# A one-core graph network on Trainium2: last layer and all-nodes gates as deeper pipelines, blend summed on GpSimd, finer look-up table

## The edit

The last layer runs further ahead: five gathers before the first group instead of three, normalisation four groups ahead, weighting two; mean, maxima, gathered rows and the rows to be updated get pairs of buffers in XD (freed by reading those rows back from DRAM), the sums scan stands ahead of the scaling, and the turned result is added one group later, so that a group's writes are waited for two groups later. ACT normalises after the tanh, and its sigmoid table is loaded ahead by name. In the all-nodes stage centre, variance and turning run two to five units ahead, the eight tiles Y and pairs of n and blend tiles stand in XD, POOL adds n and z(h - n), and four transposes turn the sum back, one unit later. The look-up uses the source's low 8 bits in two one-hots of 128, four matmuls of 196 columns, and picks among 196.

```diff
                 def look(i, k, columns):
-                    pe.wait_ge(sem("l1 hot"), i + 1)
+                    pe.wait_ge(sem("l1 hot"), 2 * i + 2)
                     for c in columns:
                         if not (isinstance(i, int) and i == 0 and c < 4):
                             pe.wait_ge(sem("l1 picked"), 8 * i + c - 3)
                         at = (c % 2) * 512 + (c // 2) * P
-                        for n in range(2):
-                            ins = nc.tensor.matmul(PS[LOOK[c % 4]][:, 0:2 * HIN], TY[k][:, 1, at:at + P], WHERE[:, n, :],
-                                                   start=(n == 0), stop=(n == 1))
+                        for a in range(2):
+                            for n in range(2):
+                                ins = nc.tensor.matmul(PS[LOOK[c % 4]][:, 0:HIN], HOT[k][:, a, at:at + P], WHERE[:, n, a * HIN:(a + 1) * HIN],
+                                                       start=(a + n == 0), stop=(a + n == 2))
                         ins.then_inc(sem("l1 looked"), 1)
...
-                    nc.vector.tensor_scalar(TY[k][:, 1, :], TY[k][:, 0, :], col(C_LANE), None, ALU.is_equal).then_inc(sem("l1 hot"), 1)
+                    for a in range(2):
+                        nc.vector.tensor_scalar(HOT[k][:, a, :], TY[k][:, 0, :], col((C_LANE, C_LANE2)[a]), None, ALU.is_equal).then_inc(sem("l1 hot"), 1)
...
-                        nc.vector.scalar_tensor_tensor(out=picked[c % 4], in0=GROUPS, scalar=key[:, c:c + 1], in1=PS[LOOK[c % 4]][:, 0:2 * HIN],
+                        nc.vector.scalar_tensor_tensor(out=picked[c % 4], in0=GROUPS, scalar=key[:, c:c + 1], in1=PS[LOOK[c % 4]][:, 0:HIN],
                                                        op0=ALU.is_equal, op1=ALU.mult, accum_out=found[k][:, c:c + 1]).then_inc(sem("l1 picked"), 1)
 
...
-        assert UNITS == CYCLE * DROUNDS + 6
+        CYCLE = 8
+        DROUNDS = (UNITS - 10) // CYCLE
+        assert UNITS == CYCLE * DROUNDS + 10
         OD = [XG[k][0:DP] for k in range(2)]
...
+                def combine(i, k):
+                    pool.wait_ge(sem("d z(h - n)"), i + 1)
+                    if not (isinstance(i, int) and i < 2):
+                        pool.wait_ge(sem("d back"), i - 1)
+                    pool.sem_inc(sem("d pool turn"), 1)
+                    nc.gpsimd.tensor_tensor(FD1[k], ND[k], FD0[k], ALU.add).then_inc(sem("d f"), 1)
...
-                    if unit_exists(i + 3):
-
-                        pool.wait_ge(sem("d o turn"), i + 1)
-                        biased(i + 3, n + (j % 2) + 1, (j + 3) % CYCLE)
-                    if unit_exists(i + 2):
-                        newton(i + 2, j)
-                pool.sem_inc(sem("d o turn"), 1)
+                    if unit_exists(i + 4):
+                        newton(i + 4, j % 2)
+                    combine(i, j % 2)
+                    if unit_exists(i + 6):
+                        biased(i + 6, n + 3, (j + 6) % CYCLE)
                 units(pool, body)
 
...
                     k = j % 2
                     act.wait_ge(sem("d n sum"), i + 1)
-                    nc.scalar.activation(ND, PS[7][:, 0:DW], ACT.Tanh, bias=col(C_DIN)).then_inc(sem("d n"), 1)
+                    if not (isinstance(i, int) and i < 2):
+                        act.wait_ge(sem("d f"), i - 1)
+                    nc.scalar.activation(ND[k], PS[7][:, 0:DW], ACT.Tanh, bias=col(C_DIN)).then_inc(sem("d n"), 1)
+                    if unit_exists(i + 2):
+                        ht(i + 2, (j + 2) % 4)
                     if unit_exists(i + 1):
-                        ht(i + 1, 1 - k)
-                    if unit_exists(i + 2):
-                        ln_square(act, k, "d", i + 2)
+                        gate_r(i + 1, 1 - k)
+                    if unit_exists(i + 5):
+                        ln_square(act, 1 - k, "d", i + 5)
                     if unit_exists(i + 1):
-                        gates(i + 1, 1 - k)
+                        gate_z(i + 1, 1 - k)
...
+                def back(i, k):
+                    pe.wait_ge(sem("d f"), i + 1)
+                    if not (isinstance(i, int) and i == 0):
+                        pe.wait_ge(sem("d o"), i)
+                    for j in range(4):
+                        ins = nc.tensor.transpose(PS[0][0:DP, j * P:(j + 1) * P], FD1[k][:, j * DP:(j + 1) * DP], ident[:])
+                    ins.then_inc(sem("d back"), 1)
...
-                    more = unit_exists(i + 1)
-                    if more:
-                        start(i + 1, 1 - j % 2)
-
-                    pe.wait_ge(sem("d z(h - n)"), i + 1)
-                    for j in range(4):
-                        for t in (ND, FD0):
-                            ins = nc.tensor.matmul(PS[0][0:DP, j * P:(j + 1) * P], t[:, j * DP:(j + 1) * DP], ident[:],
-                                                   start=(t is ND), stop=(t is FD0))
-                    ins.then_inc(sem("d back"), 1)
-                    if more:
-                        finish(i + 1)
+                    finish(i)
+                    if unit_exists(i + 2):
+                        turn(i + 2, j % 2)
+                    if unit_exists(i + 1):
+                        gates(i + 1, (j + 1) % 4)
+                    if began(i - 1):
+                        back(i - 1, 1 - j % 2)
                 units(pe, body)
+                back(UNITS - 1, 1)
...
+                    if began(i - 2):
+                        output(i - 2, n - 1, k, (j + 6) % CYCLE)
+                    if unit_exists(i + 4):
+                        ln_var(dve, k, "d", i + 4)
+                    if unit_exists(i + 3):
+                        ln_out(dve, 1 - k, "d", i + 3)
+                    if unit_exists(i + 5):
+                        centre(i + 5, 1 - k, (j + 5) % CYCLE)
                     dve.wait_ge(sem("d n"), i + 1)
-                    nc.vector.tensor_tensor(FD0, HTD[k], ND, ALU.subtract).then_inc(sem("d h - n"), 1)
-                    if unit_exists(i + 2):
-                        ln_var(dve, k, "d", i + 2)
+                    if not (isinstance(i, int) and i < 2):
+                        dve.wait_ge(sem("d f"), i - 1)
+                    nc.vector.tensor_tensor(FD0[k], HTD[j % 4], ND[k], ALU.subtract).then_inc(sem("d h - n"), 1)
                     dve.wait_ge(sem("d z"), i + 1)
                     dve.wait_ge(sem("d h - n"), i + 1)
-                    nc.vector.tensor_tensor(FD0, FD0, ZD[k], ALU.mult).then_inc(sem("d z(h - n)"), 1)
+                    nc.vector.tensor_tensor(FD0[k], FD0[k], ZD[k], ALU.mult).then_inc(sem("d z(h - n)"), 1)
                     if unit_exists(i + 1):
                         reset(i + 1, 1 - k)
-                    dve.wait_ge(sem("d back"), i + 1)
-                    dve.wait_ge(sem(f"d written {k}"), 16 * n + 16)
-                    nc.vector.tensor_tensor(OD[k], rows(PS[0][:])[0:DP], YD[j][0:DP], ALU.add).then_inc(sem("d o"), 1)
-                    if unit_exists(i + 2):
-                        ln_out(dve, k, "d", i + 2)
-                    dve.wait_ge(sem("d o"), i + 1)
-                    dve.sem_inc(sem("d o turn"), 1)
...
         both = [slice(h * 512, (h + 1) * 512) for h in range(2)]
         with nc.Block() as block:
             @block.gpsimd
             def _(pool):
-                pool.sem_inc(sem("l3 rows free"), 2)
...
+                    gather_rows(i, i % 2)
+
+                def body(i, r, k):
+                    if exists(i + 5):
+                        gather_rows(i + 5, 1 - k)
+                    if began(i - 1):
+                        write_rows(i - 1, r - 1 + k, 1 - k)
+                rounds(pool, body, first=2, peel=2, tail=4)
+                write_rows(NPAIR - 1, NPAIR // 2, 0)
...
+                normalise(3, 1)
+                gather_stage(act, 5, 1, "l3")
 
                 def body(i, r, k):
-                    if exists(i + 3):
-
-                        gather_stage(act, i + 3, 1 - k, "l3")
                     if exists(i + 1):
-                        operands(i + 1)
-                    if exists(i + 2):
-                        ln_square(act, k, "l3", i + 2)
+                        mean_squared(i + 1, 1 - k)
                     act.wait_ge(sem("l3 total"), i + 1)
                     nc.scalar.activation(OT, PS[3][:], ACT.Identity, bias=col(C_POST)).then_inc(sem("l3 out"), 1)
+                    if exists(i + 1):
+                        std(i + 1, 1 - k)
+                    nc.scalar.preload_act_table_set("sigmoid_and_others")
                     act.wait_ge(sem("l3 gate r"), i + 1)
                     nc.scalar.activation(ZR[:, 512:1024], PS[5][:], ACT.Sigmoid, bias=col(C_R)).then_inc(sem("l3 sr"), 1)
-                    if exists(i + 1):
-                        mean_squared(i + 1)
                     act.wait_ge(sem("l3 gate z"), i + 1)
                     nc.scalar.activation(ZR[:, 0:512], PS[4][:], ACT.Sigmoid, bias=col(C_Z)).then_inc(sem("l3 sz"), 1)
```

(142 more changed lines are left out.)

310 lines of the change are left out of this document (176 added, 134 removed).

## The computation

```python
m = x @ W                                  # x: 50000 x 64
h = concat([ew * m[dst], ew * m[src], ew * (edge_attr[:, :3] @ We + be)]) @ Wpre + bpre
mean, mn, mx, std = segment mean, min, max, std of h by dst     # 0 where no edge ends
o1 = concat([mean, mn, mx, std]); o2 = o1 * (logd / avg_log); o3 = o2 * (avg_log / logd)
out = concat([m, o1, o2, o3]) @ Wpost + bpost
gi = out @ Wih + bih;  gh = x @ Whh + bhh
r = sigmoid(ir + hr);  z = sigmoid(iz + hz);  n = tanh(i_n + r * h_n)
return x + (1 - z) * n + z * x             # x inside is relu(layernorm(x))
```

## Baseline

| Stretch of the span (us) | Work in it | PE busy | DVE busy | ACT busy | POOL busy | granted PE clock |
|---|---|---|---|---|---|---|
| 800 to 1000 | layer 1 | 131.33 | 182.62 | 37.84 | 113.37 | 0.76 |
| 2000 to 2100 | all-nodes units | 81.44 | 64.28 | 37.96 | 52.83 | 1.00 |
| 2700 to 2800 | last layer's groups | 78.68 | 69.45 | 54.41 | 63.12 | 0.87 |

### Its profile

One profiled execution on the slowest core, in us unless ns is written; L12 is line 12 of the kernel. 1 busy time (PEld: TensorE's weight loads), 2 busy tenths in 40 slices (PEclk: granted clock), 3 DMA queues, 4 the chain that ended last, 5 costly groups with the idle time before them and its releaser, 6 DMA issues. The chain is left out here.

```text
span 3032.4 us, 28690 instructions
## 1 busy us (share of the span) xinstructions
PE 1913.0 (63%) x5928; PEld 936.9 (31%) x5928; DVE 2097.5 (69%) x3788; ACT 863.4 (28%) x1464; POOL 1604.3 (53%) x2113
## 2 busy tenths in 40 slices
PE   2479999985666411366512115888884878778775
PEld 2334444432333201122211113444442333333332
DVE  6767777768999799455467885666654866667664
ACT  0000000001121222354400222333332645545553
POOL 1077777746555460677522214555544666666664
PEclk9889999996777655677755557999996998998897
DMA  2124444332211111111133001222213332333330
GB/s 60 32 79 125 128 128 124 112 101 50 51 45 47 24 52 58 30 25 24 19 103 120 19 21 45 60 61 60 58 48 84 106 85 84 95 92 86 96 94 30
DMA packets 128962, 209.19 MB, mean 69 GB/s; under 512 B 39007, under 2 KB 60390, under 8 KB 128071
## 3 DMA queue, kind: packets, MB, share of 16 engines
q1 hardware_dynamic: 86560, 170.73, 18.5%
q0 software_dynamic: 38400, 37.35, 6.4%
q10 hardware_dynamic: 3958, 0.63, 0.1%
HBM read 170.27 MB, written 66.66 MB: 78 GB/s over the span
## 5 line engine op out<-in xcount | busy, mean ns | idle before, releaser
L1124 POOL DMA_INDIRECT G<-ta,ST x400 | 399.2, 998 | 309.9 <-issue 111.9
L1129 PE MATMUL ps<-ident,H 128*128 128x128 f32 x500 | 125.4, 398 | 500.4 <-DVE H L894 500.4
L1013 PE MATMUL ps<-big,W0S 128*128 128x512 f32 x800 | 354.3, 596 | 7.5 <-DVE big L1053 7.5
L878 ACT ACTIVATE SQ<-XC 128x512 f32<-128x512 f32 x200 | 125.9, 630 | 667.6 <-DVE XC L873 640.7
L2074 POOL DMA_INDIRECT out_dram<-XG,SCT x200 | 249.2, 1246 | 113.4 <-issue 58.1
L1124 POOL DMA_INDIRECT G<-tb,ST x200 | 194.1, 970 | 188.1 <-issue 146.0
L951 POOL DMA_INDIRECT G<-in_x_dram,ST x200 | 191.4, 957 | 157.9 <-ACT ST L918 97.9
L1129 PEld LDWEIGHTS ps<-ident,H 128*128 128x128 f32 x500 | 80.5, 198 | 577.6 <-DVE H L894 575.1
L959 POOL DMA_INDIRECT XG<-in_x_dram,ST x200 | 192.4, 962 | 62.8 <-issue 62.8
L1013 PEld LDWEIGHTS ps<-big,W0S 128*128 128x128 f32 x800 | 149.5, 192 | 177.9 <-issue 169.9
L868 DVE TENSOR_TENSOR Y<-G,CB 128x512 f32<-128x512 f32 x50 | 34.8, 696 | 240.9 <-DMA G<-tb,ST 129.5
(11 more groups left out here) (446 smaller groups left out, 4673.7 us busy)
## 6 DMA issues: line engine op xcount, KB each, us to landing
ta<-XD SPq DMA_DIRECT2D x50, 256.0 KB
W0S<-ew_d SPq DMA_DIRECT2D x25, 512.0 KB
TY<-rcnt_d SPq DMA_DIRECT2D x25, 512.0 KB, 3.8
ta<-in_x_dram SPq DMA_DIRECT2D x25, 500.0 KB
tb<-in_x_dram SPq DMA_DIRECT2D x25, 500.0 KB
G<-in_x_dram SPq DMA_DIRECT2D x50, 250.0 KB
out_dram<-XG SPq DMA_DIRECT2D x50, 250.0 KB
FL<-same_prev_d SPq DMA_DIRECT2D x150, 64.0 KB, 2.5
```

The source lines that it names most:

```text
L878: nc.scalar.activation(SQ[k][:], XC[k][:], ACT.Square).then_inc(sem(name + " squares"), 1)
L1013: ins = nc.tensor.matmul(PS[2 + 2 * h + m][:], W0S[:, g, 2 * m:2 * m + 2, :].rearrange("p l o -> p (l o)"), MASKED[h][g], start=(g == 0), ...
L1124: nc.gpsimd.indirect_dma_start(G[k][:, c, :], None, table, bass.IndirectOffsetOnAxis(ap=ST[k][:, 0, c:c + 1], axis=0)).then_inc(sem(f"{nam ...
L1129: ins = nc.tensor.transpose(out[:, j * P:(j + 1) * P], hrow(k, j), ident[:])
```

## Measured

The edit saved 2.9% of the run time.

The changed kernel takes 2941.31 us (2939.83 to 2943.2 over four executions), the kernel before 3033.11 us beside it: a ratio of 0.9713 (95% interval 0.9691 to 0.9734), 92 us less. The profiled execution has a span of 2939.7 us against 3032.4 us.

What follows compares the result with a forecast made beforehand. It took a VectorE and ScalarE loop to bound the last layer, GpSimd the all-nodes units and VectorE layer 1. Gains of 68, 5 and 20 us sum to 93 us, so 2939 us, between 2890 and 2998.

Steps and rivals of the forecast that it cites:

- The wait of the last layer: Last layer: the write wait and VectorE's wait for late gathers go, 88 us less over 25 groups.
- What limits the last layer afterwards: Last layer: a loop through VectorE and ScalarE, 25.3 us a group, with GpSimd at about 22 us under it.
- The longer fill: Start of the last layer: two more gathers ahead of the first group cost about 20 us, leaving about 68 us won.
- The all-nodes unit: All-nodes stage: GpSimd limits a unit at about 8.3 us, from 8.51; 10 us won over 50 units, 5 us net.
- The look-up: Layer 1, VectorE over 90% busy: picks go from 620 towards 420 ns; 20 us won after second one-hot and TensorE waits.

## Afterwards

### Why the forecast time was right, and where its terms were not

The change made the kernel 92 us faster, 3033.1 to 2941.3 us, and the main cause is one wait. In the last layer GpSimd waited after each group's eight indirect writes until they had landed, and only then issued the next gathers, for which VectorE waited 6.54 us of a 28.8 us group. With this wait alone put off by two groups, and the order of work on all engines as before, the kernel took 2953.8 us, 76 us less than before; with the whole new last layer and nothing else 2942.5 us, the same as the whole change.

**The wait of the last layer: right.** The forecast took the write wait and the late gathers behind it for what the change removes, 3.5 us in each of 25 groups, 88 us. The 24 intervals between groups got 91 us shorter together. That the two sums agree is in part luck: the first three intervals, whose gathers lay ahead before the change too, won nothing, and the next nineteen fell by 4.6 us each, from 28.4 to 23.8 us.

**What limits the last layer afterwards: the wrong engine.** The forecast summed a loop through VectorE and ScalarE to 25.3 us and put GpSimd at about 22 us beneath it. The loop takes 23.4 us; that is the pace of the changed kernel's first fourteen groups, which live on the five groups gathered ahead, and of all steady groups when half of the gathers are left out. GpSimd's queue takes 24.5 us, and the chain of waits goes through it. So the loop was summed 1.9 us too long and GpSimd 2.5 us too short. GpSimd's sixteen issues got 1.4 us longer together than before the change: a gather's went from 970 to 1245 ns and a write's from 1270 to 1169, eight of each a group. An indirect DMA held up by one of the two scans took 1.8 to 2.9 us and ended some 0.75 us after the scan. With one scan replaced by two reductions, beside which an issue takes 0.95 to 0.97 us, the last layer's intervals were 11 us shorter together and the kernel 10 us faster than the changed one (5 us of that lie within what the kernel before differs by from one batch of runs to the next, 3028.4 to 3033.1 us).

The Trainium skill, page "SBUF — State Buffer", section "Who interferes with whom", says that a VectorE instruction with two SBUF inputs contends with a GpSimd instruction that reads SBUF. The trace agrees: the scan reads two SBUF operands and the issue reads its offsets from SBUF, and it was held to 2.29 us beside the scan and not beside the reductions with one input. For the issue of a DMA, though, the section tells of a probe in which a `tensor_tensor` did not stall it; the scan, which it does not name, did here, and the measurement decides.

**The longer fill: mis-sized.** It was put at 20 us; from the last layer's first DMA to its first output bias 60.7 us passed before and 64.2 us after, 3.5 us more. So the last layer gave 86 us where 68 were forecast.

**The all-nodes unit: the number met by luck.** The forecast had GpSimd become the limit at 8.3 us a unit, with the fill taking half of the gain back. Its own terms give less: 8.51 us, less 2.13 and 0.34 us of idle time, plus 1.4 us for the sum, are 7.4 us. GpSimd's turn does take 8.15 us in the changed kernel without its wait, because in each unit three of its small Newton steps last 0.58, 0.40 and 0.70 us instead of 0.20 beside VectorE's denser work. Yet a steady unit takes 8.7 us, 0.54 us of it a wait for VectorE's variance. Over the first forty intervals the unit went from 8.65 to 8.79 us; the mean of 8.23 us comes from the last nine units, for which most work had been done ahead (8.26 to 5.72 us). So the stage won 1 us for 5, and not in the way that was forecast.

Beside GpSimd stands a wait that the forecast did not have: VectorE's output waits 3.4 us a unit for the store of the unit two before, whose buffer it takes. That store goes out 9.8 us after its output, 0.17 us before the change, because SyncE's queue has the load eight units ahead in front of it, which waits for GpSimd's bias add. GpSimd's work is thus inside the way from a store to the next output. With the blend's sum back on TensorE in the new order, the wait was 2.8 us, a unit 8.14 us and the kernel 22 us less than the changed one; with each transfer also cut into 112 and 13 partitions the wait fell to 0.5 us, a unit to 7.28 us, and the kernel by 40 us more. That the queue's order makes the store late is read from the trace and was not tried by itself.

The Trainium skill, page "DMA: Bandwidth & Descriptors", section "Why a DMA increments its semaphore by 16 and not by 1", says that such a DMA uses the largest number of engines up to 16 that divides the slowest dimension on both sides, by which 125 partitions would get 5 and 112 get 16. The trace agrees as far as it goes: at their peak the uncut transfers kept the 16 engines busy to 3 tenths in the mean, and 5 of 16 are 0.31, while the cut ones reached 7 tenths and about 240 GB/s for 127; no row here counts the engines of one transfer.

**The look-up: wrong.** The forecast took layer 1 for VectorE's, since VectorE is busy there for over 90% of the time, and put down 20 us for picks of about 420 instead of 620 ns. The picks did fall to 416 ns, 40 us in all; layer 1 took 356.4 us for 355.6. The idle time ahead of the picks rose by 28 us, and a second one-hot cost 10 us. The picks of the second four columns need TensorE's look-up, and in its queue this stood behind products and two totals of the group before. With both totals moved behind the look-up nothing was won, since TensorE then idled 2.19 us and came back at a granted clock of 0.50, 1.2 GHz; with one of them left in front of the products the clock was 0.95, near 2.4 GHz, and the kernel took 2913.1 us, 28 us less. The failed step is to read a busy share as a limit, without asking whose turn comes after the shortened instruction.

The total of 93 us forecast and 92 measured thus hides a last layer that gave 18 us more, a look-up that gave 20 less, an all-nodes stage that gave 4 less, and 6 us of differences in stages that were not changed.

### What to carry to other kernels

An in-order queue that waits for its own writes ahead of the next loads delays whoever needs those loads; put such a wait off until the buffer is needed again, and try that one line before a reordering. When an instruction is made shorter, look at which engine's turn ends the next wait: where TensorE is next, what stands ahead in its queue and what keeps its clock up both count. And after a gain look for the limit just beneath: here 24.5 us of GpSimd lay on a loop of 23.4 us, so that half of the gathers taken away won only 15 us. Take a stage's pace from its steady part: the mean of 8.23 us a unit hid that the steady units had got longer. And when loads are moved further ahead, look at what stands behind them in the same queue: here it was the stores.

### What the runs showed of the hardware that was not expected

An indirect DMA's issue on GpSimd took 0.94 to 0.97 us alone and up to 2.9 us beside a 2.35 us scan with two SBUF operands: of the 40 issues of the changed kernel over 1.7 us between 2400 and 2800 us, 34 end 0.75 to 0.84 us after such a scan. GpSimd's small Newton steps, 0.20 us each in the kernel before, behaved likewise (timeline of the changed kernel):

```profile
2004.99 0.69 DVE L2031 SCALAR_TENSOR_TENSOR XC<-SM,XD 128x512 f32<-128x512 f32 x1
2005.16 0.58 POOL L1906 TENSOR_TENSOR big<-big 128x8 f32<-128x8 f32 x1
2005.60 0.68 DVE L2072 TENSOR_TENSOR XD<-big,XD 128x500 f32<-128x500 f32 x1
2005.93 0.40 POOL L1909 TENSOR_SCALAR big<-big 128x8 f32<-128x8 f32 x1 [0.20 <-POOL big L1906]
2006.38 0.68 DVE L2075 TENSOR_TENSOR XD<-XD,big 128x500 f32<-128x500 f32 x1
2006.41 0.70 POOL L1911 TENSOR_TENSOR big<-big 128x8 f32<-128x8 f32 x1
2006.97 0.73 DVE L2037 SCALAR_TENSOR_TENSOR S<-ps,cols,big 128x500 f32<-128x500 f32 x1
2007.20 0.20 POOL L1904 TENSOR_TENSOR big<-big 128x8 f32<-128x8 f32 x1
```

In each of the 23 units between 2000 and 2200 us the same three steps are long, and each ends 0.06 us after a VectorE instruction with two SBUF operands (L2031, L2072, L2075); beside L2037, one of whose operands lies in PSUM (ps), a step takes 0.20 us. No run changed these instructions.

And 250 KB transfers from 125 partitions became about twice as fast at their peak, 127 to 240 GB/s, by a cut at partition 112.
